# A gated graph network on one core: the bias of the gates from kept copies in place of products

## The chip, the cores and the metric

The kernel runs on one core of one Trainium2 chip. Its time is the device time of one execution in microseconds; three timed runs are given, and one execution was recorded by the hardware profiler.

## The reference, cut to what matters

The program is a chain of four graph layers on 1354 nodes with 256 features. The third layer is a gated graph network; it starts from `h` (1354 x 256) and a symmetric adjacency matrix `A`, and takes five steps:

```python
for _ in range(5):
    s_in  = state @ in_W.T + in_b
    s_out = state @ out_W.T + out_b
    a_in, a_out = Af @ s_in, AfT @ s_out
    a = concat([a_in, a_out, state])
    r = sigmoid(a @ r_W.T + r_b)
    z = sigmoid(a @ z_W.T + z_b)
    h_hat = tanh(concat([a_in, a_out, r * state]) @ h_W.T + h_b)
    state = (1 - z) * state + z * h_hat
```

The kernel sums the neighbours' states first and multiplies by weights folded from `in_W`, `out_W` and the gates' weights afterwards. So the biases `in_b` and `out_b` come in multiplied by a node's degree, and what is added to a gate before its function is a sum of outer products: a bias row times the degree, and a constant row. It is the same in all five steps.

## The kernel before, in words

`gated_network` (L1385) has two parts, and the matrix `A` is symmetric here, so it runs with `sides` = 1. `gate_weights` (L1402) makes the folded weights `gw` (a high and a low part), the bias rows `bw` (6 x 768: three rows and their rounding rests) and `deg` (6 x 1354: the degrees and ones that belong to them). There TensorE first multiplies the adjacency matrix by small tiles of ones (L1472, L1475) that GpSimd fills (L1450 to L1458), then transposes the state (L1480), and, once the weights have arrived from memory, forms the bias rows (L1489, L1491) and the folded weights (L1498).

`gated_steps` (L1548) runs the steps: four in a loop and one behind it. The nodes lie along the free dimension in three chunks of 512, 512 and 330. PSUM has two banks `sums` and six banks `gate`: 0 and 1 for the reset gate r, 2 and 3 for the update gate z, 4 and 5 for the candidate. Each engine has its own program in a written order, and semaphores with counted values join them:

- TensorE adds up the neighbours' states of a chunk in f16 (`add_up`, L1604), 44 products a chunk, and then does the stage `gates` of a chunk: for each bank m a wait for `gate_out` (the bank has been read), one bias product of 6 rows (L1646), six products on the sums (`steps_uv`) and, for banks 0 to 3, six on the state (`steps_st`, both L1631). Banks 4 and 5 get their last six products, on r times the state (`steps_rs`), behind a wait for `rs_lo`. The order in a step is: sums 0, sums 1, gates 0, sums 2, gates 1, gates 2. Inside gates 1 and gates 2, behind bank 3, and between the steps TensorE turns the new state of a chunk by transposes (`turn`, L1668) into what the next step's sums read; between the steps it also begins the next sums (`begin`, 16 products each).
- ScalarE applies the functions while reading the banks (sigmoid L1719, tanh L1729), makes the high parts (sums L1703, state L1710, reset state L1722) and copies the turned tiles (L1740).
- VectorE makes the low parts (L1769, L1776, L1786), r times state (L1784) and the update (L1795 to L1799).

The lines that the change touches on TensorE are these:

```python
for m in range(6):
    pe.wait_ge(gate_out, 6 * G + m + 1)
    pe.matmul(gate[m][:, 0:w], bw[:, m * 128:(m + 1) * 128], deg[:, a:a + w], start=True, stop=False)
    mm = products(gate[m], m, range(M), pair, w, False, False)
```

The functions in full:

Of the kernel before, what the change touches and what calls it, by code (L numbers as in the profile page):

```python
# [4 lines left out]
F32 = mybir.dt.float32  # L5
F32R = mybir.dt.float32r
# [7 lines left out]
N, D = 1354, 256  # L14
# [1370 lines left out]
def gated_network(nc, g, d, tag, sides):  # L1385

    with ExitStack() as ctx:
        s = Scope(nc, ctx, "ggnn" + tag)
        gw = [s.sb(f"gw{i}", [128, 2 * sides + 2, 3 * D], F32R) for i in range(2)]
        bw = s.sb("bw", [6, 3 * D], F32R)
        deg = s.sb("deg", [6, N], F32R)
        nm = [s.sb(f"nm{i}", [128, NT, D], F16) for i in range(2)]
        gate_weights(nc, g, d, tag, sides, gw, bw, deg, nm)
        gated_steps(nc, g, tag, sides, gw, bw, deg, nm)


def gate_weights(nc, g, d, tag, sides, gw, bw, deg, nm):  # L1402
# [4 lines left out]
    with ExitStack() as ctx:  # L1407
# [12 lines left out]
        bhi = s.sb("bhi", [6, 3 * D], F32R)  # L1420
        blo = s.sb("blo", [6, 3 * D], F32)
        bank = [s.ps(f"bank{i}", [128, 512], F32) for i in range(8)]
        w_in, v, lhs_ok, g_mm, hi_ok, lo_ok, own_ok, b_mm, d_mm, d_ok, turned, nhi, nlo = (
            s.sem(k) for k in ("w_in", "v", "lhs_ok", "g_mm", "hi_ok", "lo_ok", "own_ok", "b_mm", "d_mm", "d_ok",
                               "turned", "nhi", "nlo"))
        block = s.block()
        HALF = 3 * D // 2
        prods = [(side, k, n) for side in range(sides) for k in range(2) for n in range(2)]
# [14 lines left out]

        @block.gpsimd
        def _(pool):
            n = 0
            for m in (blhs, elhs, dlhs, dl1):
                ap = m[:, :, :, :] if m is blhs else m[:, :, :] if m is dlhs else m[:, :]
                n += 1
                pool.memset(ap, 0.0).then_inc(lhs_ok, 1)  # L1450
                pool.wait_ge(lhs_ok, n)
            pool.memset(one16[:, :], 1.0).then_inc(lhs_ok, 1)
            pool.wait_ge(lhs_ok, 5)
            for q in range(2):
                for side in range(2):
                    pool.memset(dlhs[:, side if sides == 2 else 0, side + 3 * q:side + 3 * q + 1], 1.0).then_inc(lhs_ok, 1)
                pool.memset(elhs[:, 2 + 3 * q:3 + 3 * q], 1.0).then_inc(lhs_ok, 1)
                pool.memset(dl1[:, 2 + 3 * q:3 + 3 * q], 1.0).then_inc(lhs_ok, 1)  # L1458
            pool.wait_ge(w_in, n_in)
            for q in range(2):  # L1460
                for side in range(2):
                    pool.tensor_copy(blhs[:, side, :, side + 3 * q], bcol[:, side, :]).then_inc(lhs_ok, 1)
# [53 lines left out]
        @block.vector  # L1516
        def _(dve):
            c = Chain(dve, v)
            c.done(dve.reduce_sum(first3[:, :], g.ident[0:6, 0:3], AX.X))
            c.step(dve.reduce_sum(last3[:, :], g.ident[0:6, 3:6], AX.X))  # L1520
            for q, (a, w) in enumerate(CHV):
                dve.wait_ge(d_mm, q + 1)
                dve.tensor_copy(deg[:, a:a + w], bank[6 + q % 2][0:6, 0:w]).then_inc(d_ok, 1)
            for t in range(NT):
                dve.wait_ge(nhi, t + 1)
                dve.scalar_tensor_tensor(out=nm[1][:, t, :], in0=bank[t % 4][:, 0:D], scalar=STATE_SCALE,
                                         in1=nm[0][:, t, :], op0=ALU.mult, op1=ALU.subtract).then_inc(nlo, 1)
            for k in range(2):
                dve.wait_ge(hi_ok, k + 1)
                dve.tensor_tensor(gw[1][:, own + k, :], wst[:, 4 + k, :], gw[0][:, own + k, :].bitcast(F32),  # L1530
                                  ALU.subtract).then_inc(own_ok, 1)
            for half in range(2):
                cols = slice(half * HALF, (half + 1) * HALF)
                ps = bank[4 + half][0:6, 0:HALF]
                dve.wait_ge(b_mm, half + 1)
                c.step(dve.tensor_copy(bhi[:, cols], ps))
                c.step(dve.tensor_tensor(blo[:, cols], ps, bhi[:, cols].bitcast(F32), ALU.subtract))
                c.step(dve.tensor_scalar(blo[:, cols], blo[:, cols], last3[:, 0:1], None, ALU.mult))
                c.done(dve.scalar_tensor_tensor(out=bw[:, cols], in0=bhi[:, cols].bitcast(F32), scalar=first3[:, 0:1],
                                                in1=blo[:, cols], op0=ALU.mult, op1=ALU.add))  # L1540
            for n, (side, k, half) in enumerate(prods):
                dve.wait_ge(hi_ok, n + 3)
                cols = slice(half * HALF, (half + 1) * HALF)
                dve.tensor_tensor(gw[1][:, 2 * side + k, cols], bank[n % 4][:, 0:HALF],
                                  gw[0][:, 2 * side + k, cols].bitcast(F32), ALU.subtract).then_inc(lo_ok, 1)


def gated_steps(nc, g, tag, sides, gw, bw, deg, nm):  # L1548
# [4 lines left out]
    with ExitStack() as ctx:  # L1553
# [3 lines left out]
        st = [s.sb(f"st{p}", [128, 2, CW], F32R) for p in range(2)]  # L1557
        rs = [s.sb(f"rs{p}", [128, 2, CW], F32R) for p in range(2)]
        rsf, r, z = (s.sb(k, [128, 2, CW], F32) for k in ("rsf", "r", "z"))
        ht = rsf  # L1560
        sums = [s.ps(f"sums{i}", [128, 512], F32) for i in range(2)]
        gate = [s.ps(f"gate{i}", [128, 512], F32) for i in range(6)]
# [2 lines left out]
        st_hi, st_lo, rz_mm, h_mm, gate_out = (s.sem(k) for k in ("st_hi", "st_lo", "rz_mm", "h_mm", "gate_out"))  # L1565
        rs_ok, rs_hi, rs_lo, upd, new_ok = (s.sem(k) for k in ("rs_ok", "rs_hi", "rs_lo", "upd", "new_ok"))
        last_mm, last_hi, last_lo = (s.sem(k) for k in ("last_mm", "last_hi", "last_lo"))
        block = s.block()


# [6 lines left out]
        def turn_bank(c, q):  # L1577

            return (sums[number[("turn", c, q)] % 2], sums_mm) if c < 2 else (gate[q], last_mm)

        def each_step(eng, whole):

# [4 lines left out]
        @block.gpsimd  # L1587
        def _(pool):

            pool.sem_inc(sums_lo, 2)  # L1590
            pool.sem_inc(gate_out, 6)
            pool.sem_inc(rz_mm, 4)
            pool.sem_inc(h_mm, 2)
            pool.sem_inc(last_lo, 2)

        @block.tensor
        def _(pe):
# [27 lines left out]
            def products(out, m, ks, parts, w, start, stop):  # L1625
                n = 0
                for k, (hi, lo) in zip(ks, parts):
                    col = slice(m * 128, (m + 1) * 128)
                    for wp, x in ((gw[0], hi), (gw[0], lo), (gw[1], hi)):
                        n += 1  # L1630
                        mm = pe.matmul(out[:, 0:w], wp[:, k, col], x, start=start and n == 1,  # L1631
                                       stop=stop and n == 3 * len(ks))
                return mm

            def gates(step, c, turn_last_chunk):
                a, w = CHV[c]
# [6 lines left out]
                pe.wait_ge(st_lo, G + 1)  # L1643
                for m in range(6):
                    pe.wait_ge(gate_out, 6 * G + m + 1)
                    pe.matmul(gate[m][:, 0:w], bw[:, m * 128:(m + 1) * 128], deg[:, a:a + w], start=True, stop=False)  # L1646
                    mm = products(gate[m], m, range(M), pair, w, False, False)
                    if m < 4:
                        mm = products(gate[m], m, (M, M + 1), spair, w, False, True)
                        mm.then_inc(rz_mm, 1)  # L1650
                    if m == 3 and turn_last_chunk:
                        turn(step, c - 1)
# [19 lines left out]
            def whole(step, last):  # L1672
# [6 lines left out]
                if not last:  # L1679
                    begin(step + 1, 0)  # L1680
                    turn(step, 2)
                    begin(step + 1, 1)

            begin(0, 0)
            begin(0, 1)
            each_step(pe, whole)

        @block.sync
# [5 lines left out]
        def _(act):  # L1694
# [11 lines left out]
            def state_high(step, c):  # L1706
# [2 lines left out]
                act.wait_ge(rz_mm, 4 * G + 4)  # L1709
                act.activation(st[0][:, :, 0:w], g.hT[:, :, a:a + w], ACT.Copy).then_inc(st_hi, 1)  # L1710

            def gates(step, c, turn_last_chunk):
                w = CHV[c][1]
                G = 3 * step + c
                for m in range(4):
# [4 lines left out]
                    if m == 1:  # L1720
                        act.wait_ge(rs_ok, G + 1)
                        act.activation(rs[0][:, :, 0:w], rsf[:, :, 0:w], ACT.Copy).then_inc(rs_hi, 1)  # L1722
                if c < 2:
                    state_high(step, c + 1)
                if turn_last_chunk:
                    turned_high(step, c - 1)
                for m in range(2):
                    act.wait_ge(h_mm, 2 * G + m + 3)
                    act.activation(ht[:, m, 0:w], gate[4 + m][:, 0:w], ACT.Tanh).then_inc(gate_out, 1)  # L1729

            def turned_high(step, c):
                t0, k = FT[c]
# [11 lines left out]
            def whole(step, last):  # L1744
# [2 lines left out]
                gates(step, 1, not last)  # L1747
                gates(step, 2, not last)
                if not last:
                    turned_high(step, 2)  # L1750
                    state_high(step + 1, 0)
                    sums_high(step + 1, 0)
                    sums_high(step + 1, 1)

            state_high(0, 0)
            sums_high(0, 0)
            sums_high(0, 1)
            each_step(act, whole)
# [2 lines left out]
        def _(dve):  # L1761
# [55 lines left out]
            def whole(step, last):  # L1817
# [15 lines left out]
                if not last:  # L1833
                    turned_low(step, 2)
                    state_low(step + 1, 0)

            state_low(0, 0)
            each_step(dve, whole)

# [189 lines left out]
```

## Time and profile before

| | |
|---|---|
| timed runs | 1347.38 us median of 3 (1346.39 to 1347.45) |
| profiled execution, first to last instruction | 1341.9 us |
| its time outside that span | not recorded; the median lies 5.5 us above the span |
| TensorE products, busy | 1121.5 us, 84% of the span |
| TensorE weight loads, busy | 835.7 us, 62% |
| VectorE, busy | 727.4 us, 54% |
| ScalarE, busy | 357.0 us, 27% |
| GpSimd, busy | 177.5 us, 13% |
| mean granted clock of TensorE | 0.910 of 2.4 GHz |

The shares are means over stages with different limits. The gated network's steps lie between 666 and 1062 us, its weights are made between 612 and 645 us. In the rows below a time in front is the start in us from the span's beginning, the number behind it the length of the group; PE is TensorE's products, PEld its weight loads, DVE VectorE, ACT ScalarE, POOL GpSimd. "6*128 6x512" is a product with 6 rows of weights for 128 outputs and 512 columns. What stands in brackets is idle time of that engine just before, and what ended it; "issue" is time in which it waited for nothing that the profile shows.

### The profile page before, as it was taken

What the parts mean: (1) busy time and instruction counts of PE and PEld (TensorE: products, weight loads), DVE (VectorE), ACT (ScalarE), POOL (GpSimd) and SP (SyncE); (2) the same over time, 40 slices, a digit from 0 to 9 for tenths busy, and PEclk for the clock granted to TensorE, in tenths of its full rate; (3) what the DMA queues carried; (4) which work ended last, traced back from release to release, by engine and by line L of the source; (5) the groups of instructions that cost most, each with busy time, mean ns of one, the idle gap of its engine ahead of it and who ended that gap; (6) DMA issues with size and microseconds to landing.
All of it is one profiled execution on the core that took longest, in us unless ns stands there. A gap on an engine that the chain in (4) does not pass through costs nothing. (4 is left out here: it accounts for less than half of the span.)

```text
span 1341.9 us, 19594 instructions
## 1 busy us (share of the span) xinstructions
PE 1121.5 (84%) x7618; PEld 835.7 (62%) x7618; DVE 727.4 (54%) x1226; ACT 357.0 (27%) x674; POOL 177.5 (13%) x160
## 2 busy tenths in 40 slices
PE   3699975999995889688999999999999765587763
PEld 3578842888883468363467675666756543486662
DVE  4452357999975460664134232342323245999976
ACT  4242033333325200413222222232222133121111
POOL 1000002346440000310000000000000010323312
PEclk9889987999996789797999999999999888688887
DMA  7000000000000000103000000000000000000001
GB/s 255 15 1 0 1 33 1 1 0 0 0 1 25 1 1 0 37 4 103 0 1 1 0 0 0 0 0 0 0 0 0 2 15 2 1 1 0 0 11 42
DMA packets 14103, 18.72 MB, mean 14 GB/s; under 512 B 3561, under 2 KB 11904, under 8 KB 14026
## 3 DMA queue, kind: packets, MB, share of 16 engines
q1 hardware_dynamic: 13754, 17.46, 3.9%
q8 instruction: 45, 0.74, 0.2%
q14 instruction: 32, 0.26, 0.1%
q10 hardware_dynamic: 272, 0.26, 0.1%
HBM read 16.33 MB, written 1.39 MB: 13 GB/s over the span
## 5 line engine op out<-in xcount | busy, mean ns | idle before, releaser
L1044 DVE SCALAR_TENSOR_TENSOR gat8h_neg<-gat8h_row,gat_hj,g_AT 128x512 f16<-128x512 f32 (+1 forms) x264 | 163.2, 697 | 12.6 <-ACT gat8h_parts L1024 6.8
L945 PE MATMUL gat8h_ag<-gat8h_vv,gat8h_neg 128*128 128x260 f16 x968 | 169.5, 276 | 0.0
L947 PE MATMUL gat8h_ag<-gat8h_vv,g_AT 128*128 128x130 f16 x968 | 168.0, 221 | 0.0
L1044 DVE SCALAR_TENSOR_TENSOR gat3h_neg<-gat3h_row,gat_hj,g_AT 128x640 f16<-128x640 f32 (+1 forms) x176 | 151.2, 942 | 3.3 <-PE gat3h_row L922 3.3
L1631 PE MATMUL steps_gate<-steps_uv,ggnns_gw 128*128 128x512 f32 (+1 forms) x540 | 135.4, 386 | 0.0
L1604 PE MATMUL steps_sums<-g_AT,ggnns_nm 128*128 128x512 f16 (+1 forms) x660 | 129.0, 354 | 2.9 <-PEq L46 1.9
L1631 PEld LDWEIGHTS steps_gate<-steps_uv,ggnns_gw 128*128 128x128 f32 x540 | 90.1, 188 | 30.7 <-issue 19.5
L945 PE MATMUL gat3h_ag<-gat3h_vv,gat3h_neg 128*128 128x132 f16 x968 | 105.7, 237 | 3.4 <-DVE gat3h_neg L1044 3.2
L945 PEld LDWEIGHTS gat8h_ag<-gat8h_vv,gat8h_neg 128*128 128x128 f16 x968 | 94.8, 98 | 19.7 <-issue 2.7
L945 PEld LDWEIGHTS gat3h_ag<-gat3h_vv,gat3h_neg 128*128 128x128 f16 x968 | 99.8, 108 | 8.2 <-DVE gat3h_neg L1044 6.0
L947 PE MATMUL gat3h_ag<-gat3h_vv,g_AT 128*128 128x66 f16 x968 | 104.8, 207 | 0.0
L1604 PEld LDWEIGHTS steps_sums<-g_AT,ggnns_nm 128*128 128x128 f16 x660 | 63.4, 98 | 65.2 <-DVE steps_uv L1769 3.4
L947 PEld LDWEIGHTS gat3h_ag<-gat3h_vv,g_AT 128*128 128x128 f16 x968 | 96.6, 105 | 0.0
L947 PEld LDWEIGHTS gat8h_ag<-gat8h_vv,g_AT 128*128 128x128 f16 x968 | 94.8, 98 | 0.0
L1321 POOL TENSOR_TENSOR g_x<-g_x,l_mb 128x256 f32<-128x256 f32 x22 | 22.8, 1069 | 520.4 <-issue 445.2
L1631 PE MATMUL steps_gate<-steps_st,ggnns_gw 128*128 128x512 f32 (+1 forms) x360 | 83.1, 366 | 0.0
L1631 PEld LDWEIGHTS steps_gate<-steps_st,ggnns_gw 128*128 128x128 f32 x360 | 64.2, 188 | 9.9
L1024 ACT ACTIVATE gat8h_parts<-gat8h_ag 128x260 f32<-128x260 f32 x88 | 33.8, 384 | 112.1 <-PE gat8h_ag L947 112.1
L1769 DVE SCALAR_TENSOR_TENSOR steps_uv<-steps_sums,steps_uv 128x512 fp32r<-128x512 f32 (+1 forms) x30 | 18.9, 629 | 70.9 <-ACT steps_uv L1703 69.9
L1089 PE MATMUL gat1h_ag<-l_val,gat1h_pt 128*128 128x257 f32 x242 | 55.6, 395 | 0.7 <-DVE gat1h_pt L1107 0.7
L1795 DVE TENSOR_TENSOR steps_rsf<-steps_rsf,g_hT 128x1024 f32<-128x1024 f32 (+1 forms) x15 | 16.5, 1100 | 70.3 <-ACT steps_rsf L1729 70.3
L412 PE MATMUL cosl_ag<-cos_wh,cosl_pt 128*128 128x257 f32 x242 | 53.0, 380 | 1.8 <-DVE g_x L470 1.8
(332 smaller groups left out, 1673.4 us busy)
## 6 DMA issues: line engine op xcount, KB each, us to landing
load_stage<-in_adj_dram SPq DMA_DIRECT2D x10, 677.0 KB, 10.7
g_x<-in_x_dram SPq DMA_DIRECT2D x1, 1280.0 KB
out_dram<-g_x SPq DMA_DIRECT2D x10, 128.0 KB
l_mw<-in_L_lin_dram SPq DMA_DIRECT2D x2, 512.0 KB, 3.9
gates_wst<-in_r_WT_dram SPq DMA_DIRECT2D x1, 768.0 KB
gates_wst<-in_z_WT_dram SPq DMA_DIRECT2D x1, 768.0 KB
gates_wst<-in_h_WT_dram SPq DMA_DIRECT2D x1, 768.0 KB
l_aw<-in_L_W_dram SPq DMA_DIRECT2D x1, 512.0 KB, 3.7
```

The source lines that it names most:

```text
L412: mm = pe.matmul(ag[r % 4][:, 0:D + 1], pt[c][:, t, off:off + 128], wh[:, t, :], start=t == 0, stop=t == NT - 1)
L945: pe.matmul(out, neg[e % MB][c][:, t, off:off + 128], vv[e][:, t, 0:4, :], start=t == 0, stop=False)
L947: mm = pe.matmul(out[:, 2 * V1:4 * V1], g.AT[:, t, (a + i) * 128:(a + i + 1) * 128], vv[e][:, t, 4:6, :], start=False, stop=t == NT - 1)
L1024: act.activation(parts[e][:, a:a + k, :, :], ag[n % NB][:, 0:k * 4 * V1].rearrange("p (i q o) -> p i q o", q=4, o=V1), ACT.Copy).then_inc( ...
L1044: dve.scalar_tensor_tensor(out=neg[e % MB][c][:, t, :], in0=row[c][:, :, :].rearrange("p q i -> p (q i)")[:, 0:wd], scalar=hj[:, t, bass.d ...
L1089: mm = pe.matmul(ag[r % NB][:, 0:V1], pt[c][:, t, (r % 4) * 128:(r % 4 + 1) * 128], b.val[:, t, :], start=t == 0, stop=t == NT - 1)
L1321: pool.tensor_tensor(g.x[:, t, :], g.x[:, t, :], b2[:, :], ALU.add).then_inc(xb_ok, 1)
L1604: mm = pe.matmul(sums[number[("sum", c, m)] % 2][:, 0:w], nm[p][:, t, f * 128:(f + 1) * 128], adj[:, t, a:a + w], start=t + p == 0, stop=t ...
L1631: mm = pe.matmul(out[:, 0:w], wp[:, k, col], x, start=start and n == 1, stop=stop and n == 3 * len(ks))
L1769: dve.scalar_tensor_tensor(out=uv[c % 2][1][:, m, 0:w], in0=sums[n % 2][:, 0:w], scalar=1.0 / STATE_SCALE, in1=uv[c % 2][0][:, m, 0:w].bit ...
L1795: dve.tensor_tensor(ht[:, :, 0:w], ht[:, :, 0:w], old, ALU.subtract).then_inc(upd, 1)
```

## The change

The tiles `bw` and `deg` get 128 rows, of which those from the seventh on are zero; GpSimd clears both at the head of `gate_weights`. When `gated_steps` begins, 16 bias products fill the gate banks, chunk after chunk (2, 1, 0; for chunk 0 only banks 2 to 5), and ScalarE and VectorE copy them into two new tiles in SBUF, `bias01` and `bias25`. From then on ScalarE writes the kept bias into a gate bank by a copy (`seed`) as soon as the bank has been read for the chunk before, and the stage's products add to what lies there, behind a second wait, for `seeded`. Banks 0 and 1 of chunk 0 keep their bias product, since between the steps these banks hold the transposes; it has 128 rows now. The last chunk's bias products of the beginning (chunk 0) stay in the banks for the first step. With `sides` = 2 nothing of this is used but the wider tiles. The diff, without the declarations:

```diff
@@ gate_weights, GpSimd
+            pool.memset(deg[:, :].bitcast(F32), 0.0).then_inc(rest_zero, 1)
+            pool.memset(bw[:, :].bitcast(F32), 0.0).then_inc(rest_zero, 1)
             n = 0
             for m in (blhs, elhs, dlhs, dl1):
...
@@ gate_weights, VectorE
+            dve.wait_ge(rest_zero, 2)
             for q, (a, w) in enumerate(CHV):
                 dve.wait_ge(d_mm, q + 1)
-                dve.tensor_copy(deg[:, a:a + w], bank[6 + q % 2][0:6, 0:w]).then_inc(d_ok, 1)
+                dve.tensor_copy(deg[0:6, a:a + w], bank[6 + q % 2][0:6, 0:w]).then_inc(d_ok, 1)
...
@@ gated_steps
+        seeds = sides == 1
+        bias01 = s.sb("bias01", [128, 2, N - 512], F32) if seeds else None
+        bias25 = s.sb("bias25", [128, 4, N], F32) if seeds else None
...
+        def bias(m, a, w):
+            return bias01[:, m, a - 512:a - 512 + w] if m < 2 else bias25[:, m - 2, a:a + w]
+
+        def copy_bias(eng, copy, n, m, copied):
+            c = 2 - n
+            if c == 0 and m < 2:
+                return
+            a, w = CHV[c]
+            eng.wait_ge(bias_mm, 6 * n + m + 1 - (2 if c == 0 else 0))
+            copy(bias(m, a, w), gate[m][:, 0:w]).then_inc(copied, 1)
...
+            pool.sem_inc(seeded, 6)
@@ gated_steps, TensorE
+            def degrees(m, c):
+                a, w = CHV[c]
+                return pe.matmul(gate[m][:, 0:w], bw[:, m * 128:(m + 1) * 128], deg[:, a:a + w], start=True, stop=True)
+
+            def bias_rows(n):
+                c = 2 - n
+                for m in range(6):
+                    if n >= 1:
+                        pe.wait_ge(bias_act if m % 2 == 0 else bias_dve, 3 * (n - 1) + m // 2 + 1)
+                    if c > 0 or m >= 2:
+                        degrees(m, c).then_inc(bias_mm, 1)
...
                 for m in range(6):
                     pe.wait_ge(gate_out, 6 * G + m + 1)
-                    pe.matmul(gate[m][:, 0:w], bw[:, m * 128:(m + 1) * 128], deg[:, a:a + w], start=True, stop=False)
+                    if seeds:
+                        pe.wait_ge(seeded, 6 * G + m + 1)
+                    if not seeds or (c == 0 and m < 2):
+                        degrees(m, c)
                     mm = products(gate[m], m, range(M), pair, w, False, False)
...
+            if seeds:
+                bias_rows(0)
             begin(0, 0)
+            if seeds:
+                bias_rows(1)
             begin(0, 1)
+            if seeds:
+                bias_rows(2)
@@ gated_steps, ScalarE
+            def seed(c, m):
+                a, w = CHV[c]
+                act.activation(gate[m][:, 0:w], bias(m, a, w), ACT.Copy).then_inc(seeded, 1)
...
                     if m == 1:
                         act.wait_ge(rs_ok, G + 1)
                         act.activation(rs[0][:, :, 0:w], rsf[:, :, 0:w], ACT.Copy).then_inc(rs_hi, 1)
+                        if seeds and c < 2:
+                            act.wait_ge(gate_out, 6 * G + 2 + 6)
+                            seed(c + 1, 0)
+                            seed(c + 1, 1)
...
                 for m in range(2):
                     act.wait_ge(h_mm, 2 * G + m + 3)
                     act.activation(ht[:, m, 0:w], gate[4 + m][:, 0:w], ACT.Tanh).then_inc(gate_out, 1)
+                    if seeds and c < 2:
+                        act.wait_ge(gate_out, 6 * G + 3 + m + 6)
+                        seed(c + 1, 2 + m)
+                if seeds and c < 2:
+                    act.wait_ge(gate_out, 6 * G + 6 + 6)
+                    seed(c + 1, 4)
+                    seed(c + 1, 5)
...
                 if not last:
+                    if seeds:
+                        act.wait_ge(gate_out, 6 * (3 * step + 2) + 6 + 6)
+                        act.sem_inc(seeded, 2)
+                        for m in range(2, 6):
+                            seed(0, m)
                     turned_high(step, 2)
                     state_high(step + 1, 0)
...
             state_high(0, 0)
+            for n in range(3 if seeds else 0):
+                for m in range(0, 6, 2):
+                    copy_bias(act, lambda o, i: act.activation(o, i, ACT.Copy), n, m, bias_act)
@@ gated_steps, VectorE
+            for n in range(3 if seeds else 0):
+                for m in range(1, 6, 2):
+                    copy_bias(dve, dve.tensor_copy, n, m, bias_dve)
             state_low(0, 0)
```

## Rows read from the trace of the kernel before

**Rows 1.** busy time per engine over the five steps (us, instructions, clock)

```profile
666.00:1059.00 393.00, 392.19 (x1831) 266.56 (x1830) 126.04 (x137) 106.35 (x173) 0.00 (x0) 1.00 0.00 0
```

**Rows 2.** groups by line and shape, the bias line (count, busy us, mean ns)

```profile
L1646 PE MATMUL steps_gate<-ggnns_deg,ggnns_bw 6*128 6x512 f32 x60 | 29.7, 495 | 0.0
```

**Rows 3.** order of time, a 512 chunk (start, length, engine, line, idle before)

```profile
755.81 0.18 PEld L1646 LDWEIGHTS steps_gate<-ggnns_deg,ggnns_bw 6*128 6x128 f32 x1 [0.36 <-issue]
...
756.23 1.24 PEld L1631 LDWEIGHTS steps_gate<-steps_uv,ggnns_gw 128*128 128x128 f32 x6 [0.24 <-issue]
...
759.21 0.18 PEld L1646 LDWEIGHTS steps_gate<-ggnns_deg,ggnns_bw 6*128 6x128 f32 x1 [0.36 <-issue]
...
762.61 0.18 PEld L1646 LDWEIGHTS steps_gate<-ggnns_deg,ggnns_bw 6*128 6x128 f32 x1 [0.36 <-issue]
...
764.63 0.18 PEld L1646 LDWEIGHTS steps_gate<-ggnns_deg,ggnns_bw 6*128 6x128 f32 x1 [0.36 <-issue]
```

**Rows 4.** order of time, end of the same chunk (sums, reset state, next sums)

```profile
765.06 1.24 PEld L1631 LDWEIGHTS steps_gate<-steps_uv,ggnns_gw 128*128 128x128 f32 x6 [0.24 <-issue]
...
766.34 2.71 PEld L1631 LDWEIGHTS steps_gate<-steps_rs,ggnns_gw 128*128 128x128 f32 x12
766.57 2.91 PE L1631 MATMUL steps_gate<-steps_rs,ggnns_gw 128*128 128x512 f32 x12
...
769.32 2.77 PEld L1604 LDWEIGHTS steps_sums<-g_AT,ggnns_nm 128*128 128x128 f16 x21 [0.27 <-issue]
```

**Rows 5.** order of time, the 330 chunk of step 0

```profile
716.26 0.18 PEld L1646 LDWEIGHTS steps_gate<-ggnns_deg,ggnns_bw 6*128 6x128 f32 x1 [0.20 <-issue]
...
718.63 0.18 PEld L1646 LDWEIGHTS steps_gate<-ggnns_deg,ggnns_bw 6*128 6x128 f32 x1 [0.20 <-issue]
...
724.25 0.18 PEld L1646 LDWEIGHTS steps_gate<-ggnns_deg,ggnns_bw 6*128 6x128 f32 x1 [0.17 <-issue]
...
725.70 0.18 PEld L1646 LDWEIGHTS steps_gate<-ggnns_deg,ggnns_bw 6*128 6x128 f32 x1 [0.20 <-issue]
...
727.06 2.00 PE L1631 MATMUL steps_gate<-steps_rs,ggnns_gw 128*128 128x330 f32 x12
...
728.90 3.63 PE L1604 MATMUL steps_sums<-g_AT,ggnns_nm 128*128 128x512 f16 x16
```

**Rows 6.** order of time, transposes inside a 512 chunk

```profile
704.54 1.33 PEld L1631 LDWEIGHTS steps_gate<-steps_st,ggnns_gw 128*128 128x128 f32 x6
...
705.92 1.02 PEld L1668 LDWEIGHTS steps_sums<-g_ident,g_hT 128*128 128x128 f32 x8
```

**Rows 7.** order of time, first load of a gate stage after the sums

```profile
749.02 0.18 PEld L1646 LDWEIGHTS steps_gate<-ggnns_deg,ggnns_bw 6*128 6x128 f32 x1 [0.42 <-issue]
```

**Rows 8.** groups by line and shape, ScalarE's reads of a bank

```profile
L1729 ACT ACTIVATE steps_rsf<-steps_gate 128x512 f32<-128x512 f32 x20 | 12.0, 598 | 47.7 <-PE steps_gate L1631 47.7
...
L1729 ACT ACTIVATE steps_rsf<-steps_gate 128x330 f32<-128x330 f32 x10 | 4.5, 446 | 18.4 <-PE steps_gate L1631 18.4
```

**Rows 9.** order of time, ScalarE between step 0 and step 1

```profile
729.09 0.45 ACT L1729 ACTIVATE steps_rsf<-steps_gate 128x330 f32<-128x330 f32 x1 [0.47 <-PE steps_gate L1631]
...
733.00 0.87 ACT L1740 ACTIVATE ggnns_nm<-steps_gate 128x512 f16<-128x512 f32 x2 [3.46 <-PE steps_gate L1668]
```

**Rows 10.** order of time, low half of the reset state

```profile
758.90 1.23 DVE L1786 TENSOR_TENSOR steps_rs<-steps_rsf,steps_rs 128x1024 fp32r<-128x1024 f32 x1 [1.13 <-ACT steps_rs L1722]
```

**Rows 11.** groups by line and shape, clears on GpSimd

```profile
L711 POOL MEMSET gat_row<- 40x1408 f32 x2 | 2.5, 1264 | 170.8 <-POOLq L46 170.8
...
L112 POOL MEMSET g_x<- 64x256 f32 x1 | 0.3, 306 | 0.3 <-POOLq L2019 0.3
```

**Rows 12.** order of time, the gate weights ahead of the steps

```profile
614.27 4.50 PE L1472 MATMUL gates_bank<-g_AT,gates_dlhs 128*6 128x512 f16 x11 [3.33 <-POOL gates_dl L1458]
...
625.24 0.55 POOL L1462 COPY gates_blhs<-gates_bcol 128x2 f32<-128x2 f32 x4 [11.03 <-DMA gates_brow<-in_h_b_dram]
...
627.41 2.75 PE L1489 MATMUL gates_bank<-gates_wst,gates_blhs 128*6 128x384 f32 x8
```

More of the change, by code:

```diff
@@ L1394, in gated_network @@
         gw = [s.sb(f"gw{i}", [128, 2 * sides + 2, 3 * D], F32R) for i in range(2)]
-        bw = s.sb("bw", [6, 3 * D], F32R)
-        deg = s.sb("deg", [6, N], F32R)
+        bw = s.sb("bw", [128, 3 * D], F32R)
+        deg = s.sb("deg", [128, N], F32R)
         nm = [s.sb(f"nm{i}", [128, NT, D], F16) for i in range(2)]
@@ L1422, in gate_weights @@
         bank = [s.ps(f"bank{i}", [128, 512], F32) for i in range(8)]
-        w_in, v, lhs_ok, g_mm, hi_ok, lo_ok, own_ok, b_mm, d_mm, d_ok, turned, nhi, nlo = (
+        w_in, v, lhs_ok, g_mm, hi_ok, lo_ok, own_ok, b_mm, d_mm, d_ok, turned, nhi, nlo, rest_zero = (
             s.sem(k) for k in ("w_in", "v", "lhs_ok", "g_mm", "hi_ok", "lo_ok", "own_ok", "b_mm", "d_mm", "d_ok",
-                               "turned", "nhi", "nlo"))
+                               "turned", "nhi", "nlo", "rest_zero"))
         block = s.block()
@@ L1538, in _ @@
                 c.step(dve.tensor_scalar(blo[:, cols], blo[:, cols], last3[:, 0:1], None, ALU.mult))
-                c.done(dve.scalar_tensor_tensor(out=bw[:, cols], in0=bhi[:, cols].bitcast(F32), scalar=first3[:, 0:1],
+                c.done(dve.scalar_tensor_tensor(out=bw[0:6, cols], in0=bhi[:, cols].bitcast(F32), scalar=first3[:, 0:1],
                                                 in1=blo[:, cols], op0=ALU.mult, op1=ALU.add))
@@ L1567, in gated_steps @@
         last_mm, last_hi, last_lo = (s.sem(k) for k in ("last_mm", "last_hi", "last_lo"))
+        bias_mm, bias_act, bias_dve, seeded = (s.sem(k) for k in ("bias_mm", "bias_act", "bias_dve", "seeded"))
         block = s.block()
@@ L1631, in products @@
                         mm = pe.matmul(out[:, 0:w], wp[:, k, col], x, start=start and n == 1,
-                                       stop=stop and n == 3 * len(ks))
+                                       stop=stop and n == 3 * len(ks), skip_group_check=True)
                 return mm
+            def degrees(m, c):
[8 more added lines that the diff above has]
+                        degrees(m, c).then_inc(bias_mm, 1)
             def gates(step, c, turn_last_chunk):
```

## The prediction

> **What bounds the kernel now.** I read the busy time by stretch first, then the groups by line, then the order of time inside a gate stage. The program runs 1341.9 us from first to last instruction; the three timed runs have a median of 1347.38, so 5.5 us lie around the span (the profiled execution's whole time is not given, so I carry this difference along). The gated network's five steps fill 393 us of it, from 666 to 1059 us. There TensorE is busy 392.19 of 393.00 us at a granted clock of 1.00 (its 2.4 GHz level), ScalarE 106.35 and VectorE 126.04 [rows 1]. So this stretch goes as fast as TensorE's stream of products, and what is taken out of the stream comes off the time, as long as the other engines still deliver early. The 60 bias products of 512 columns are booked at 0.495 us each [rows 2], but the busy time of a pipelined product is not its price. The price is read from starts.
>
> **What one bias product costs.** A bank of a 512-node chunk is one bias product of 6 rows, six products on the sums and six on the state. From one bias weight load to the next it takes 755.81 to 759.21 = 3.40 us [rows 3]. Twelve products of 128 rows in an unbroken stream take 766.57 to 769.32 = 2.75 us, 0.229 each [rows 4]. So the bias product costs 3.40 - 2.75 = 0.65 us, almost three ordinary products. The rows show why: the weight unit is idle 0.36 us before the 6-row load and 0.24 us behind it, while all other loads lie under the product before [rows 3]. Banks 4 and 5 have only the six on the sums behind their bias product: 762.61 to 764.63 = 2.02, less 6 x 0.229 = 1.37, is 0.65; 764.63 to 766.57 = 1.94, less 1.37, is 0.57 [rows 3, 4]. A 512 chunk thus spends 5 x 0.65 + 0.57 = 3.82 us on its six. For the 330-node chunk: an ordinary product is (728.90 - 727.06)/12 = 0.153; a bank takes 718.63 - 716.26 = 2.37, less 1.84, 0.53; bank 4 takes 1.45 and bank 5 1.36, less 0.92: 0.53 and 0.44 [rows 5]. Six cost 5 x 0.53 + 0.44 = 3.09.
>
> The Trainium skill says otherwise in one place ("TensorE: Matmul & The Clock Gate", section "Why this matters for your kernels"): a single product with a small contraction takes as long as one of 128 rows. By that rule the 80 products would be worth only 50 x 0.229 + 30 x 0.153 = 16.0 us, and that is a rival below. The rows above disagree with it by a factor of almost three.
>
> **Does the hole close, or does the wait keep it open?** In the changed stream a bank's first product still waits on two semaphores, the old one and the new one for the seed. Two places of the trace show a wait in an unbroken 128-row stream. The products on the reset state wait for VectorE, and their first load follows the sums' last without a gap (766.34 against 765.06 + 1.24 = 766.30) [rows 4]. The transposes inside a stage stand behind a product that signals and behind two waits: their load starts at 705.92, 0.05 after the last load of the state (704.54 + 1.33) [rows 6]. So a wait that is already met costs nothing; I take 0, and bound it from above by the whole hole, 0.65 - 0.229 = 0.42 per bank.
>
> **The sum over the steps.** Chunk 0 keeps the products of banks 0 and 1, but with 128 rows: 3.82 - 2 x 0.229 = 3.36. In chunks 0 and 1 the first product follows the f16 sums, where the load is not hidden today (0.42 idle) [rows 7]; I charge one load there, 0.18 (the bias load's length). Chunk 0: 3.18, chunk 1: 3.64, chunk 2: 3.09, together 9.91, five steps 49.6. Eight stages have transposes after bank 3, which already hide the 0.1 that the hole had ahead of a bias load: minus 0.8. **Saved: 48.8 us.**
>
> **What ScalarE takes on.** Per step it seeds 16 banks (ten of 512, six of 330). No row shows ScalarE writing a bank; nearest are its reads of one, 0.598 and 0.446 us [rows 8]; I take those, and as bounds half and six times. That is 8.7 us more per step on an engine busy 27% of the stretch, at no cost if no product waits for it. Its queue is in order, so I look at what stands behind the seeds. (1) Banks 0 and 1 of the next chunk are seeded behind the copy of the reset state, ahead of the update gate's sigmoids: these come up to 1.2 us later, and only the update at the stage's end reads them. (2) Banks 2 to 5 are seeded around the tanh pair; at the end of a stage ScalarE works some 2 us into the next one, whose bank 2 TensorE reaches 2 x 12 products later, 5.5 us (3.7 at 330). What this could delay is the reset gate, needed for the last products; its low half starts at 758.90 and takes 1.23, until 760.13, while they start at 766.57 [rows 4, 10]: 6.4 us of cover, 4 or more in the shorter stage. (3) Between the steps, four seeds (2.4 us) stand between the last tanh and the copies of the turned tiles. That tanh ends at 729.09 + 0.45 = 729.54 and the copies start at 733.00 [rows 9]: 3.46 us of waiting, so they fit. Taken: 0.
>
> **What is added once.** In front of the first step 16 bias products of 128 rows fill the banks: 6 x 0.153 + 10 x 0.229 = 3.2 us. They stand between f16 sums, with five changes of type; the rows show 0.27 and 0.42 idle at such changes [rows 4, 7], I take 0.25, 1.2 us. Their copies on ScalarE and VectorE (eight each, priced like [rows 8]) lie beside 16 sums products, 3.6 us each time [rows 5]. Sum 4.4, bounds 3.2 and 6.
> GpSimd now first clears the padded degree and bias tiles, 1354 and 768 elements wide, ahead of the small tiles that the degree products wait for. A clear takes 1.264 for 1408 and 0.306 for 256 [rows 11], 0.83 ns per element: 1.22 + 0.73 = 2.0 us. TensorE runs without larger holes from the degree products at 614.27 to the bias row's products at 627.41; the weights were there at 625.24 [rows 12]. So these 2 us move everything: +2.0. Bounds: 0.4 if 1.6 of it finds cover I overlook, 4 if the engine, idle longer, stays at its lower clock for longer.
>
> **Result.** -48.8 + 4.4 + 2.0 = -42.4. The span becomes 1299.5, with the 5.5 around it **1305**, 3.1% under the median.
>
> **The rivals.**
> - The wait leaves part of the hole: half of the 0.42 stays at each of 80 boundaries, 17 back, 1322. For it: 0.42 idle ahead of the stages [rows 7], where a change of type and a wait come together. Against it stand [rows 4, 6].
> - The product goes at its ordinary price and the hole stays whole: 16.0 saved less 6.4 added, 1338. Same evidence against, stronger.
> - All additions find cover: entries and type changes free (1.8 + 1.2 less), the clears half covered: 1301.
> - The other side: ScalarE becomes the clock of the step's end. Place: the four seeds between the last tanh and the copies of the turned tiles. With a seed of s us, what passes 3.46 us delays the next step: 5 x (4s - 3.46). It starts to cost at s = 0.87 and eats the whole gain at s = 2.98; at s = 3.5 the kernel takes 1305 + 53 = 1358. For it: no row shows such a write to a bank, and the queue is in order. Against: it would have to be five times the nearest row [rows 8].
> - That the change does less than it says: if the stage waited for a seed in every bank, the same idle time would be seen at the banks; it falls to the first two cases.
>
> **How the numbers follow.** Forecast, 1301 to 1311: 62%. All covered, 1295 to 1301: 12%. Part of the hole stays, 1312 to 1328: 13%. Hole whole, around 1338: 5%. Gain eaten about evenly: 3%. Slower: 5%. The range that leaves out some 2 in 10: 1297 to 1321; it holds both ends of the added costs, and a hole of up to 0.2 at every boundary. Within 0.2% (2.7 us, about what a measurement here can tell from no change) 3%, faster 92%, slower 5%.
>
> **What would show it.** In the new profile the bias line has 26 products of 128 rows, none with a hole; the distance between two banks' first products is 2.75 at 512 and 1.84 at 330; a step is 9.8 us shorter; TensorE waits for no seed. The first products of the degree line start 2.0 later behind the clears. Wrong would be: idle time of 0.2 or more at each bank's first load (hole not closed), waits of TensorE for ScalarE's seed line, seeds above 0.9 us, a granted clock under 1.00 in the steps.

## The result, and the profile after

The changed kernel takes 1299.51 us in the median of four runs (1297.64 to 1302.59) against 1347.41: ratio 0.9643, 95% interval 0.9625 to 0.9661, 47.9 us less. Forecast were 1305 and a range of 1297 to 1321. The profiled execution took 1297.64 us and 1295.9 from first to last instruction.

The five steps again, the busy time by stretch (columns as in [rows 1]) and the groups by line and shape:

```profile
671.00:1013.00 342.00, 339.57 (x1749) 256.23 (x1747) 127.03 (x139) 139.56 (x250) 0.00 (x0) 1.00 0.00 0
```

```profile
L1759 ACT ACTIVATE steps_gate<-steps_bias 128x512 f32<-128x512 f32 x46 | 25.3, 589 | 0.5
...
L1759 ACT ACTIVATE steps_gate<-steps_bias 128x330 f32<-128x330 f32 x30 | 12.1, 439 | 0.0
...
L1659 PE MATMUL steps_gate<-ggnns_deg,ggnns_bw 128*128 128x512 f32 x20 | 7.9, 459 | 0.0
```

TensorE is still the only full engine, at clock 1.00; ScalarE has gone up by its 76 seeds, and a seed of 512 columns takes 0.589 us, as long as a read of a bank [rows 8]. The order of time in a 512 chunk, weight loads of banks 1 to 5:

```profile
749.02 1.33 PEld L1652 LDWEIGHTS steps_gate<-steps_uv,ggnns_gw 128*128 128x128 f32 x6
...
751.76 1.34 PEld L1652 LDWEIGHTS steps_gate<-steps_uv,ggnns_gw 128*128 128x128 f32 x6
...
754.51 2.71 PEld L1652 LDWEIGHTS steps_gate<-steps_uv,ggnns_gw 128*128 128x128 f32 x12
...
757.26 2.71 PEld L1652 LDWEIGHTS steps_gate<-steps_rs,ggnns_gw 128*128 128x128 f32 x12
```

A bank takes 749.02 to 751.76 = 2.74 us where it took 3.40 [rows 3], and no load of a gate stage has idle time in front though each bank now waits for two semaphores. The loads at the seams behind the f16 sums, ahead of gates 0 and gates 1 of step 1:

```profile
743.06 0.19 PEld L1659 LDWEIGHTS steps_gate<-ggnns_deg,ggnns_bw 128*128 128x128 f32 x1
...
766.27 1.25 PEld L1652 LDWEIGHTS steps_gate<-steps_uv,ggnns_gw 128*128 128x128 f32 x6
```

The 0.42 us of [rows 7] are gone too. The step's end on ScalarE, which answers [rows 9]:

```profile
723.44 0.45 ACT L1782 ACTIVATE steps_rsf<-steps_gate 128x330 f32<-128x330 f32 x1 [0.47 <-PE steps_gate L1652]
...
724.01 2.16 ACT L1759 ACTIVATE steps_gate<-steps_bias 128x512 f32<-128x512 f32 x4
...
727.35 0.87 ACT L1800 ACTIVATE ggnns_nm<-steps_gate 128x512 f16<-128x512 f32 x2 [1.18 <-PE steps_gate L1706]
```

The four seeds end 1.18 us before ScalarE has anything to do. And the gate weights, which answer [rows 12]:

```profile
611.49 1.23 POOL L1446 MEMSET ggnns_deg<- 128x1354 f32 x1 [29.14 <-POOLq L46]
...
612.66 0.74 POOL L1447 MEMSET ggnns_bw<- 128x768 f32 x1
...
614.93 4.86 PE L1474 MATMUL gates_bank<-g_AT,gates_dlhs 128*6 128x512 f16 x11 [5.17 <-POOL gates_dl L1460]
...
647.93 1.15 PE L1659 MATMUL steps_gate<-ggnns_deg,ggnns_bw 128*128 128x330 f32 x6 [1.94 <-PEq L46]
```

**Where the time went**, by starts in both traces: from GpSimd's first clear to the first product of the steps 34.07 became 36.44 us (+2.4); from there to the first gate product 19.38 became 22.46 (+3.1); four steps from gates 0 to gates 0, 331.8 became 290.0 (-41.8); the last step to the next stage's first product 69.2 became 58.9 (-10.3). Sum -46.6; the spans differ by 46.0. One step of the loop, from 749.02 [rows 7] to the first line here before, and from 743.06 to the second after, went from 82.97 to 72.44 us:

```profile
831.99 0.18 PEld L1646 LDWEIGHTS steps_gate<-ggnns_deg,ggnns_bw 6*128 6x128 f32 x1 [0.42 <-issue]
...
815.50 0.19 PEld L1659 LDWEIGHTS steps_gate<-ggnns_deg,ggnns_bw 128*128 128x128 f32 x1
```

### The profile page after: what moved, and what is told of

It is laid out like the page before. It is cut to its first block and busy times, and to the rows that moved or that the text cites. A ratio compares the mean times of both kernels' runs of the same rounds, so it can differ in the third digit from the quotient of the medians.

```text
span 1295.9 us, 19692 instructions
## 1 busy us (share of the span) xinstructions
PE 1071.5 (83%) x7554; PEld 827.3 (64%) x7554; DVE 731.9 (56%) x1234; ACT 393.5 (30%) x758; POOL 179.4 (14%) x162
## 5 line engine op out<-in xcount | busy, mean ns | idle before, releaser
L1652 PE MATMUL steps_gate<-steps_uv,ggnns_gw 128*128 128x512 f32 (+1 forms) x540 | 123.5, 369 | 0.0
L1652 PEld LDWEIGHTS steps_gate<-steps_uv,ggnns_gw 128*128 128x128 f32 x540 | 95.5, 189 | 14.8
L1024 ACT ACTIVATE gat8h_parts<-gat8h_ag 128x260 f32<-128x260 f32 x88 | 33.8, 384 | 113.3 <-PE gat8h_ag L947 113.3
L1024 ACT ACTIVATE gat3h_parts<-gat3h_ag 128x264 f32<-128x264 f32 (+1 forms) x48 | 17.9, 372 | 125.1 <-PE gat3h_ag L947 125.1
```

The lines of the kernel that those rows point to most:

```text
L1024: act.activation(parts[e][:, a:a + k, :, :], ag[n % NB][:, 0:k * 4 * V1].rearrange("p (i q o) -> p i q o", q=4, o=V1), ACT.Copy).then_inc( ...
```

## The experiments

Beside the times stands a stretch of each profile that leaves out what differs between executions elsewhere: from the read of the symmetry flag (L1378) to the start of the last product of the stage behind the steps (L1344). Before it is 476.3 us, after 428.8.

**Padding alone.** The kernel before, only with `bw` and `deg` of 128 rows and the clears:

```diff
-        bw = s.sb("bw", [6, 3 * D], F32R)
-        deg = s.sb("deg", [6, N], F32R)
+        bw = s.sb("bw", [128, 3 * D], F32R)
+        deg = s.sb("deg", [128, N], F32R)
...
```

> The kernel before with all its 90 bias products, but bw and deg padded to 128 zero rows; no seeds, nothing kept. Theory (what costs is the switch between a 6-row product and the 128-row products around it, 0.42 us of 0.65 at 512 columns and 0.38 of 0.53 at 330): 60 x 0.42 + 30 x 0.38 = 36.6 less, the clears 2.4 more, some 1313 to 1316, two thirds of the change's gain without any seed. Rival (a bias product costs its 0.65 as a product, whatever its rows; only taking it out helps): no gain, the clears add 2.4, 1350.

1314.37 us, ratio 0.9767 (0.9743 to 0.979); stretch 442.6. Weight loads around two bias products:

```profile
753.35 1.33 PEld L1634 LDWEIGHTS steps_gate<-steps_st,ggnns_gw 128*128 128x128 f32 x6
...
754.73 0.19 PEld L1649 LDWEIGHTS steps_gate<-ggnns_deg,ggnns_bw 128*128 128x128 f32 x1
...
754.95 1.35 PEld L1634 LDWEIGHTS steps_gate<-steps_uv,ggnns_gw 128*128 128x128 f32 x6
...
756.35 0.19 PEld L1649 LDWEIGHTS steps_gate<-ggnns_deg,ggnns_bw 128*128 128x128 f32 x1
```

No idle time: the bias load comes 0.05 behind the last load of the state, the next 0.03 behind it. 33.7 of the 47.5 us that the stretch loses come from zeros in 122 rows, with the price of the clears already taken off; keeping the bias and seeding it is worth the other 13.8.

**How many rows close the hole.** The same with 64 and with 96 rows (`[64, ...]`, `[96, ...]`):

> As pad_only, but with 64 rows in place of 128. If any product of less than the full height makes the stream empty itself at both ends, the idle times of 0.36 and 0.24 us stay at each of the 90 products and the time is that of before plus the clears, 1348 to 1351. Rival (the hole shrinks with the number of empty rows): about half of pad_only's gain, some 1332.

> The kernel before with its 90 bias products and bw and deg of 96 rows. The 64-row run kept the whole hole (idle 0.36 and 0.25 us around each product) and the 128-row run none. If a product of more than half the height already counts as one of full height, no load has a hole and the time is that of the 128-row run, 1312 to 1316. Rival (only equal heights flow on without a hole): 1348 to 1351.

64 rows: 1349.34 us, ratio 1.001 (0.9996 to 1.0023), stretch 479.1; 96 rows: 1310.19, ratio 0.9725 (0.9699 to 0.9752), stretch 442.6, the same as with 128. The loads with 64 rows, then with 96:

```profile
758.00 1.33 PEld L1634 LDWEIGHTS steps_gate<-steps_st,ggnns_gw 128*128 128x128 f32 x6
...
759.70 0.18 PEld L1649 LDWEIGHTS steps_gate<-ggnns_deg,ggnns_bw 64*128 64x128 f32 x1 [0.36 <-issue]
...
760.12 1.23 PEld L1634 LDWEIGHTS steps_gate<-steps_uv,ggnns_gw 128*128 128x128 f32 x6 [0.24 <-issue]
```

```profile
754.03 0.19 PEld L1649 LDWEIGHTS steps_gate<-ggnns_deg,ggnns_bw 96*128 96x128 f32 x1
...
754.26 1.35 PEld L1634 LDWEIGHTS steps_gate<-steps_uv,ggnns_gw 128*128 128x128 f32 x6
...
755.65 0.19 PEld L1649 LDWEIGHTS steps_gate<-ggnns_deg,ggnns_bw 96*128 96x128 f32 x1
```

With 64 rows the hole is what it was with 6, to the hundredth [rows 3]; with 96 it is gone. So it does not shrink with the empty rows: it is there or not, and the border lies between 64 and 96. The Trainium skill has a rule that bears on this ("TensorEngine Tiling (Array Packing)", section "Key Properties"): changing the tiling mode drains the engine; the page's list of modes (section "Available Configurations") has 32, 64 and 128 rows. The trace agrees, with 0.36 and 0.24 us idle at the two changes, if a product of 6 or 64 rows is in another mode than its neighbours of 128; that itself no row shows.

**Six rows in the changed kernel**, seeds and all, no clears (`bw` and `deg` back to `[6, ...]`, the two `memset` lines out):

> The changed kernel, seeds and all, with bw and deg of 6 rows again and without the two clears on GpSimd. The clears give back 2.4. The 10 bias products that stay in the steps cost 0.65 in place of 0.23: 4.2 more. For the 16 products of the beginning: if only a change of height costs, a group pays twice 0.4 at its ends, 1 to 2.4 more in all, and the kernel takes 1302 to 1304; if each 6-row product has its own hole, 16 x 0.4 = 6.4 more, 1308.

1303.14 us, ratio 0.9679 (0.9657 to 0.9701); stretch 432.3, 3.5 more than after.

```profile
644.60 0.90 PEld L1656 LDWEIGHTS steps_gate<-ggnns_deg,ggnns_bw 6*128 6x128 f32 x6 [2.53 <-issue]
...
645.70 1.05 PEld L1622 LDWEIGHTS steps_sums<-g_AT,ggnns_nm 128*128 128x128 f16 x6 [0.21 <-issue]
...
647.03 0.15 PEld L1622 LDWEIGHTS steps_sums<-g_AT,ggnns_nm 128*128 128x128 f16 x1 [0.28 <-issue]
...
650.95 1.22 PEld L1656 LDWEIGHTS steps_gate<-ggnns_deg,ggnns_bw 6*128 6x128 f32 x6 [0.42 <-issue]
```

Six products of 6 rows in a row load in 0.90 and 1.22 us without a hole between them; only the change at the group's ends costs. So a small product is not slow by itself: its neighbours' height makes it so. The single loads with 0.28 idle belong to eight sums products at the lower clock, whose starts are 0.43 us apart in place of 0.216: some 1.7 us in this execution, which the expectation did not have.

**Clears behind the small tiles:**

```diff
-            pool.memset(deg[:, :].bitcast(F32), 0.0).then_inc(rest_zero, 1)
-            pool.memset(bw[:, :].bitcast(F32), 0.0).then_inc(rest_zero, 1)
             n = 0
...
+            pool.memset(deg[:, :].bitcast(F32), 0.0).then_inc(rest_zero, 1)
+            pool.memset(bw[:, :].bitcast(F32), 0.0).then_inc(rest_zero, 1)
             pool.wait_ge(w_in, n_in)
```

> The changed kernel with the two clears of GpSimd moved behind the small tiles that the degree products wait for. Theory (the clears are 2.0 us on the path and cost another 0.5 by a longer low clock): 2.0 to 2.5 less, 1297, and the first degree product 3.0 to 3.5 us ahead of where it is now against the small tiles. Rival (the weights' arrival from memory sets the end of that stage): no change, 1299.5.

1296.04 us, ratio 0.9633 (0.9609 to 0.9657); the interval overlaps that of the change.

```profile
610.00 0.12 POOL L1450 MEMSET gates_blhs<- 128x24 f32 x1 [29.00 <-POOLq L46]
...
611.48 1.25 POOL L1459 MEMSET ggnns_deg<- 128x1354 f32 x1
...
611.60 4.20 PE L1474 MATMUL gates_bank<-g_AT,gates_dlhs 128*6 128x512 f16 x11 [3.34 <-POOL gates_dl L1458]
...
643.79 1.16 PE L1659 MATMUL steps_gate<-ggnns_deg,ggnns_bw 128*128 128x330 f32 x6 [1.94 <-PEq L46]
```

From GpSimd's first clear to the steps it is 33.8 us in place of 36.4: the 2.6 us are won there. The degree products start 1.60 behind the first clear, not 3.44, so 1.84 earlier; the expectation's "3.0 to 3.5" was wrong. The stretch is only 1.3 shorter, for the stage behind the steps took 1.2 longer in this execution. It is the fastest version by trace and median; the times alone do not separate it from the change.

**What the seeds cost.** No seeds (ScalarE raises the count instead, so the bias is missing from the later chunks), each seed twice, each four times (k is 2 or 4, `before` the number of seeds ahead of this one):

```diff
-                act.activation(gate[m][:, 0:w], bias(m, a, w), ACT.Copy).then_inc(seeded, 1)
+                act.sem_inc(seeded, 1)
```

```diff
+                for i in range(k - 1):
+                    act.activation(gate[m][:, 0:w], bias(m, a, w), ACT.Copy).then_inc(again, 1)
+                    act.wait_ge(again, (k - 1) * before + i + 1)
                 act.activation(gate[m][:, 0:w], bias(m, a, w), ACT.Copy).then_inc(seeded, 1)
```

> The changed kernel without the 76 seeds in the steps: ScalarE only raises the count, so the banks add up on what is left in them and the bias is missing from later chunks. Theory (the seeds lie wholly beside TensorE's stream): 1299 to 1300, no difference. Rival (some boundary waits for its seed): what they cost comes off, 2 us or more.

> The changed kernel with each seed written twice, the second behind the first's completion, so that a seed takes some 1.2 us. The prediction's rival gives the cover between the steps as 3.46 us: 4 ends x (4 x 1.2 - 3.46) = 5.4 more, 1305. The trace after shows more: the copies of the turned tiles may come 1.18 later without delay to themselves and another 1.6 before the next sums need them, so 4 x 1.2 = 4.8 of 4.9 fits: 1299.5 to 1301.

> Each seed written four times, some 2.4 us. Between the steps 4 x 2.4 = 9.6 against 4.9 of cover, 4 ends: 19 more; in the short stage four seeds stand ahead of the reset gate, whose path has room for some 1.7 us a seed: 4 x 0.7 = 2.8 in each of 5 steps, 14 more. So 1318 to 1333. Rival (ScalarE has slack enough by its busy share of 34% of the steps): 1300 to 1303.

None: 1300.94 us, ratio 0.9652 (0.962 to 0.9684), stretch 428.8, the same as with seeds. Twice: 1300.6, ratio 0.9643 (0.9612 to 0.9674), stretch 429.4. Four times: 1330.59, ratio 0.986 (0.9821 to 0.9899), stretch 459.0. The waits of the last (engine and line, what it waited for, us, times, longest), two of its stretches, and the place in order of time:

```profile
PE steps_sums L1625 <- DVE ggnns_nm L1884: 17.6, 4, 4.4
...
PE steps_gate L1652 <- DVE steps_rs L1858: 2.0, 5, 1.1
```

```profile
736.00:740.00 4.00, 0.39 (x2) 0.21 (x3) 1.27 (x3) 3.62 (x7) 0.00 (x0) 1.00 0.00 0
740.00:744.00 4.00, 4.00 (x12) 1.51 (x11) 1.67 (x2) 0.60 (x1) 0.00 (x0) 0.57 0.01 2
```

```profile
737.92 0.85 ACT L1804 ACTIVATE ggnns_nm<-steps_gate 128x512 f16<-128x512 f32 x2
...
739.61 5.75 PE L1625 MATMUL steps_sums<-g_AT,ggnns_nm 128*128 128x512 f16 x18 [4.40 <-DVE ggnns_nm L1884]
```

The place is the one that the prediction named: copies of the turned tiles behind the seeds, four times 4.40 us of idle TensorE, and 2.0 in all behind the reset state. A stall costs more than its idle time: behind this one the granted clock of the next 4 us is 0.57, mostly the 1.2 GHz level, and behind each of the four, 7 to 14 products start 0.43 us apart in place of 0.216, some 8 us in all. With 19.6 idle this makes 28 of the 30.2 us that the stretch is longer than after the change; the rest is open. Seeds of twice the length cost nothing that can be seen. Seeds of four times the length begin at 728.23 and keep the copies back until 737.92, 9.69 us, and TensorE stands for 4.40 of them: so the cover between the steps is some 5.3 us, not the 3.46 that the prediction counted.

## Why the prediction was right

Its mechanism held for the products, the waits and ScalarE; its sum was 5.5 us too small a gain. So the median lies in the band of 1295 to 1301, which the prediction gave 12% for the case that all additions find cover, and not in its main band. Of that case one part came true: the entries and the changes of type were nearly free. The clears were not half covered.

- **The price of a bias product** (0.65 and 0.53 us from starts): right. A step got 10.45 us shorter in the loop; 9.8 was forecast. That the rest of the hole belongs to the 6 rows, which the prediction supposed, is shown by the runs with 128, 96 and 64 rows. The rival by which only the ordinary price comes off would have given 1338. In six_rows six products of 6 rows load in 0.90 us, as six of 128 rows do after the change (0.91), while a 6-row product between products of 128 rows costs 0.65 in place of 0.229. The rule of the Trainium skill that the prediction sets beside that rival ("TensorE: Matmul & The Clock Gate", section "Why this matters for your kernels") is that a single product with a small contraction takes as long as one of 128 rows. It agrees with the first of these two measurements, not with the second.
- **The waits cost nothing**: right; no boundary has idle time, and taking the seeds away changes nothing.
- **The seams, the mis-sized term**: the step "I charge one load there, 0.18", with 0.25 for each change of type, took the 0.42 of [rows 7] for the price of going from f16 sums to gate products. It was the 6-row load's again. With 128 rows no idle time is left there, and the sums' stages end 0.31 and 0.23 us earlier in each step. For sums 1 of step 1, from the weight load behind the wait, before and after, to the first gate load (749.02 and 743.06), 9.60 us became 9.29:

```profile
739.42 9.18 PEld L1604 LDWEIGHTS steps_sums<-g_AT,ggnns_nm 128*128 128x128 f16 x44 [0.69 <-DVE steps_uv L1769]
...
733.77 9.18 PEld L1625 LDWEIGHTS steps_sums<-g_AT,ggnns_nm 128*128 128x128 f16 x44 [0.69 <-DVE steps_uv L1837]
```

By starts of products, step 1 saves 3.43 us in chunk 0 (with its sums), 3.99 in chunk 1 and 3.11 in chunk 2; forecast were 3.18, 3.54 and 2.99. So the five steps gave 52.1 in place of 48.8.
- **The products of the beginning**: they made their stretch 3.1 longer, not 4.4. Their ordinary price of 3.2 was right. The 1.2 for five changes of type was not: the 16 and the first 32 sums products run from 647.93 to 658.19, 10.26 us, and 32 x 0.216 + 3.2 is 10.1, so by starts some 0.15 is left of it. The 0.3 that the 6-row hole cost the sums' stage ahead of the first gate product, which ends this stretch, is gone as well.
- **The clears**: 2.4 in place of 2.0; 1.84 is the clears' delay, and the rest falls among the first degree products, at the lower clock.
- **ScalarE**: right that it hides. The price of a longer seed, 5 x (4s - 3.46), was wrong in both numbers: the loop has four such ends, not five, and the cover is 5.3. That it gives 5 x (9.69 - 3.46) = 31 us for the seeds of four times the length, and that 31.1 was measured, is luck: four stalls of 4.40 are 17.6, and some 8 of the rest come from the clock behind them, which the formula does not have.
- **Around the span**: the 5.5 us that were carried along are not all outside it. After the change, time and span of one execution differ by 1.7, and so they do in the later executions of the kernel before (1350.74 and 1348.9, as one). The profiled execution before thus took some 1343.7 us by this estimate, 3.7 under its median. By spans the forecast was 1299.5 and 1295.9 came: 3.6 of the 5.5 us are the sum's, and the other 1.9 come from which executions were profiled. Without them 1301.4 would have come, inside the main band.

## What to carry to other kernels

Price a product by the distance of starts in the stream, not by its busy time, and look at the idle time of the weight unit on both sides. A product of few rows between products of 128 rows is worth padding with zeros before it is worth removing: that alone gave 33.7 of 47.5 us here and needs no second engine; 96 rows did as well as 128, 64 did nothing. Work moved to an engine that runs beside is free until one place's cover is used up; find that place by the queue's order, and look at the clock behind a stall: in the run with seeds of four times the length 4.40 us of idle TensorE were followed by 4 us at 0.57.

## What the runs showed of the hardware

- The hole around a product of few rows is all or nothing at the heights tried: at 512 columns 0.36 and 0.24 us with 6 and with 64 rows, none with 96 or 128.
- Products of 6 rows next to each other have no hole: six loads in 0.90 us.
- Between f16 and f32 products of full height, a change costs next to nothing by starts. Going to f32, the weight unit shows no idle time. Going back, it is idle 0.27 us behind products of 512 columns, while none is shown behind those of 330 or behind transposes; but the twelve products ahead of it still take 757.48 to 760.24 = 2.76 us, 0.23 each:

```profile
757.48 2.91 PE L1652 MATMUL steps_gate<-steps_rs,ggnns_gw 128*128 128x512 f32 x12
...
760.24 6.00 PEld L1625 LDWEIGHTS steps_sums<-g_AT,ggnns_nm 128*128 128x128 f16 x44 [0.27 <-issue]
760.24 6.33 PE L1625 MATMUL steps_sums<-g_AT,ggnns_nm 128*128 128x330 f16 x44
```

- ScalarE writes 512 columns of a bank in 0.589 us and 330 in 0.439, and products then add to what it wrote.
